# Two stages of a six-layer network re-ordered: attention's transposes grouped, the mixer's step sizes in two halves, its first group written out on VectorE

**Profiler page.** How to read it: one execution, slowest core, us unless ns; L and a number is a source line. 1 busy time by engine, 2 the same in 40 slices (tenths; PEclk the granted TensorE clock), 3 DMA queues, 4 the chain that set the end, 5 groups by cost and what they waited for, 6 DMA issues and landing times. The chain is left out here.

```text
span 2515.6 us, 39297 instructions
## 1 busy us (share of the span) xinstructions
PE 2459.0 (98%) x14024; PEld 2024.1 (80%) x14024; DVE 1869.2 (74%) x2562; ACT 1150.3 (46%) x2725; POOL 1121.2 (45%) x927
## 2 busy tenths in 40 slices
PE   8999899999999999999999999989999999999999
PEld 5667788888888888888888887778888888888886
DVE  4798995986977968859869779556677676766675
ACT  3544343443343443334433433446566566656551
POOL 5332755546655655555466555633223223223113
PEclk9999999999999999999999999989999999999999
DMA  5100431321412303313214122111011011110100
GB/s 187 59 30 24 168 113 39 122 92 55 148 41 92 122 30 122 108 44 122 92 55 148 42 92 84 59 42 35 23 31 49 18 35 45 30 28 26 57 3 34
DMA packets 71476, 172.62 MB, mean 69 GB/s; under 512 B 9296, under 2 KB 17616, under 8 KB 62864
## 3 DMA queue, kind: packets, MB, share of 16 engines
q1 hardware_dynamic: 64304, 165.37, 19.1%
q10 hardware_dynamic: 7008, 4.98, 0.6%
HBM read 165.08 MB, written 5.24 MB: 68 GB/s over the span
## 5 line engine op out<-in xcount | busy, mean ns | idle before, releaser
L270 PE MATMUL pair<-XH,d_w_hi 128*128 128x512 f32 x1160 | 471.5, 406 | 2.9 <-DVE d_gated L1821 1.7
L271 PE MATMUL pair<-XL,d_w_hi 128*128 128x512 f32 x1160 | 459.8, 396 | 0.0
L272 PE MATMUL pair<-XH,d_w_lo 128*128 128x512 f32 x1160 | 459.3, 396 | 0.0
L1671 POOL TENSOR_TENSOR d_decay<-d_decay,d_cb 128x1024 f32<-128x1024 f32 x128 | 311.3, 2432 | 137.1 <-DVE d_decay L1798 137.1
L1798 DVE TENSOR_TENSOR_SCAN d_decay<-d_decay,m_delta 128x1024 f32<-128x1024 f32 x128 | 364.2, 2847 | 1.5 <-DVE d_dtg L1766 1.5
L1652 POOL TENSOR_TENSOR d_w_lo<-d_w,d_w_hi 128x512 fp32r<-128x512 f32 x144 | 188.7, 1312 | 266.9 <-ACT d_w_hi L1477 266.2
L270 PEld LDWEIGHTS pair<-XH,d_w_hi 128*128 128x128 f32 x1160 | 218.5, 188 | 60.3 <-issue 13.0
L1783 DVE SCALAR_TENSOR_TENSOR d_hs<-pair,d_conv,d_hs 128x1016 f32<-128x1016 f32 (+2 forms) x192 | 242.8, 1264 | 29.2 <-ACT d_hs L1502 24.7
L272 PEld LDWEIGHTS pair<-XH,d_w_lo 128*128 128x128 f32 x1160 | 218.3, 188 | 52.9
L271 PEld LDWEIGHTS pair<-XL,d_w_hi 128*128 128x128 f32 x1160 | 218.6, 188 | 47.3 <-issue 0.2
L1676 POOL TENSOR_TENSOR d_gated_lo<-d_gated,d_gated_hi 128x512 fp32r<-128x512 f32 x128 | 173.5, 1358 | 159.9 <-ACT d_gated_hi L1521 159.9
(11 more groups left out here) (305 smaller groups left out, 6085.1 us busy)
## 6 DMA issues: line engine op xcount, KB each, us to landing
d_decay<-token_decays SPq DMA_DIRECT2D x64, 1024.0 KB, 4.9
d_w<-in_L_w_groups SPq DMA_DIRECT2D x144, 256.0 KB, 2.7
e_w<-in_L_w_heads SPq DMA_DIRECT2D x80, 256.0 KB, 2.7
d_wo<-in_L_wo_groups SPq DMA_DIRECT2D x64, 256.0 KB, 4.9
e_ctx<-in_ctx_t SPq DMA_DIRECT2D x8, 512.0 KB, 9.0
context_keys<-k_out SPq DMA_DIRECT2D x9, 256.0 KB, 2.2
X<-in_x SPq DMA_DIRECT2D x8, 256.0 KB, 10.6
b_ctx<-in_ctx SPq DMA_DIRECT2D x8, 256.0 KB, 11.6
```

What stands on the lines that cost most here:

```text
L270: pe.matmul(out, wh, xh, start=first, stop=False)
L271: pe.matmul(out, wh, xl, start=False, stop=False)
L272: return pe.matmul(out, wl, xh, start=False, stop=last)
L1671: pool.tensor_tensor(r, r, GM_[:], ALU.mult).then_inc(q["scores"], 1)
```

**Timings so far.**

| what | value |
|---|---|
| median of 3 runs | 2518.42 us |
| the profiled execution's own time | 2517.3 us |
| its span | 2515.6 us |
| TensorE busy (PE) | 2459.0 us, 98% |
| VectorE (DVE) | 1869.2 us, 74% |
| ScalarE (ACT) | 1150.3 us, 46% |
| GpSimd (POOL) | 1121.2 us, 45% |
| granted TensorE clock, mean | 0.992 |
| PE busy, granted clock, 260 to 280 us (the mixer's first group) | 14.82 of 20 us, 0.91 |
| PE busy, granted clock, 1640 to 1660 us (attention begins) | 14.96 of 20 us, 0.75 |
| PE busy, 1800 to 2200 us (attention's steps) | 398.93 of 400 us |
| PE busy, 2440 to 2460 us (attention ends) | 18.11 of 20 us |

**Task.**

```python
# fourth layer, the mixer
proj = einsum('bsd,ed->bse', x, in_proj_w)          # gate | hBC | dt
hBC = silu(causal_conv(hBC, conv_w, 4 taps) + conv_b)
hs, Bm, Cm = split(hBC)
dt = clip(softplus(dt + dt_bias), 0, 100)           # the step sizes, one per token and head
A_dt = dt * -exp(A_log)
L = exp(segsum(A_dt))                               # decays between the tokens of a sequence
Y = einsum(Cm, Bm, L, hs * dt) + hs * D
y = group_rms_norm(Y * silu(gate)) * norm_w
x = layernorm(x + y @ out_proj_w.T)
# fifth layer, cross-attention on concat(context, x)
q, k, v = rms_norm(x @ Wq), rms_norm(kv @ Wk), kv @ Wv
x = layernorm(x + softmax(q k^T / sqrt(128)) v @ Wo)
# sixth layer
x = layernorm(x + x @ kernel + bias + lora(x))
```

**Change tried.** Three parts. (1) Step sizes: each operation of the chain handles 512 tokens instead of 1024, twice, interleaved with the first convolutions; the decays are stored in two transfers. (2) On VectorE the mixer's first group is written out ahead of the loop, with the first scan of decays before the mask of the scores, and with the turned tile's product before the second tile's scans. (3) In attention the three groups of transposes stand directly behind one another, on all engines the step is re-ordered to fit, and the last steps (the drain) are ordered anew.

```diff
-    def exp(self, act):
-        act.wait_ge(q["u"], 2)
-        act.activation(self.N[:], self.U[:], ACT.Abs).then_inc(q["abs"], 1)
-        act.wait_ge(q["abs"], 1)
-        act.activation(self.EX[:], self.N[:], ACT.Exp, scale=-1.0).then_inc(q["exp"], 1)
+    def exp(self, act, h):
+        q, t = self.q, self.half(h)
+        act.wait_ge(q["u"], h + 1)
+        act.activation(self.N[:, t], self.U[:, t], ACT.Abs).then_inc(q["abs"], 1)
+        act.wait_ge(q["abs"], h + 1)
+        act.activation(self.EX[:, t], self.N[:, t], ACT.Exp, scale=-1.0).then_inc(q["exp"], 1)
...
 # ScalarE, ahead of the mixer's groups
+                steps.exp(act, 0)
                 evac(0, 0, (0,))
-                steps.exp(act)
+                steps.log(act, 0)
+                steps.exp(act, 1)
                 evac(0, 0, (1,))
                 w_hi(0, 3)
-                steps.log(act)
+                steps.log(act, 1)
+                steps.decay(act, 0)
                 evac(0, 1)
+                steps.decay(act, 1)
                 w_hi(0, 4)
-                steps.decay(act)
                 evac(0, 2)
...
 # VectorE, ahead of the mixer's groups
                 steps.biased(v, 0)
+                steps.one(v, 0)
                 conv(0, 0, (0,))
                 steps.biased(v, 1)
-                steps.one(v)
+                steps.rest(v, 0)
+                steps.ratio(v, 0)
+                steps.one(v, 1)
+                steps.clip(v, 0)
                 conv(0, 0, (1,))
-                steps.rest(v)
-                steps.steps(v)
-                conv(0, 1, (0,))
-                steps.copied(v)
-                conv(0, 1, (1,))
+                steps.rest(v, 1)
+                steps.ratio(v, 1)
+                steps.clip(v, 1)
+                conv(0, 1)
+                steps.copied(v, 0)
+                steps.copied(v, 1)
                 v.wait_ge(steps.q["copied"], 2)
                 token_table(0)
                 conv(0, 2)
+                v.wait_ge(steps.q["delta"], 1)
+                decay(0, 0, 0)
                 v.wait_ge(steps.q["mask"], 2)
                 cb_mask(0)
-                v.wait_ge(steps.q["delta"], 1)
-                decay(0, 0, 0)
                 decay(0, 0, 1)
                 v.wait_ge(q["tok_par"], START + 1)
-                with v.Fori(0, GM - 1) as g:
+                xdt(0, 0)
+                conv(0, hs_item(1))
+                decay(0, 1, 0)
+                gated(0, 0)
+                decay(0, 1, 1)
+                xdt(0, 1)
+                conv(0, hs_item(2))
+                decay(0, 2, 0)
+                decay(0, 2, 1)
+                group(0, begun=2)
+                with v.Fori(1, GM - 1) as g:
                     group(g)
...
 # TensorE, attention
                 project_kv(2)
-                turn_probs(0)
+                project_q(2)
                 score(1)
-                project_q(2)
-                turn_k(2)
                 for n in range(U - 3):
+                    turn_k(n + 2)
+                    turn_probs(n)
+                    turn_q(n + 2)
+                    if n:
+                        out(n - 1)
+                    project_kv(n + 3)
                     attend(n)
-                    turn_q(n + 2)
-                    project_kv(n + 3)
-                    turn_probs(n + 1)
+                    project_q(n + 3)
                     score(n + 2)
-                    project_q(n + 3)
-                    turn_k(n + 3)
-                    out(n)
...
 # VectorE, attention: one step
-                    o_lo(n)
+                    softmax_max(n + 1)
+                    k_lo(n + 2)
+                    probs_lo(n)
                     q_lo(n + 2)
+                    softmax_sum(n + 1)
+                    if n:
+                        acc(n - 1)
                     k_var(n + 3)
                     v_lo(n + 3)
                     k_norm(n + 3)
-                    probs_lo(n + 1)
-                    softmax_max(n + 2)
+                    o_lo(n)
                     q_copy(n + 3)
-                    softmax_sum(n + 2)
-                    k_lo(n + 3)
-                    acc(n)
                     q_var(n + 3)
...
 # TensorE, the last steps
                 out(U - 2)
                 attend(U - 1)
-                adapters_a(3)
-                turns(4, 5)
-                out(U - 1)
+                turns(4)
                 adapters_b(0)
+                out(U - 1)
+                turns(5)
                 adapters_b(1)
-                turns(6, 7)
+                turns(6)
                 low(0)
                 for b in range(NB):
                     if b + 1 < NB:
                         low(b + 1)
                     base(b)
+                    if b == 0:
+                        turns(7)
```

More of the change, by code:

```diff
@@ L1003, in __init__ @@
         self.U, self.N, self.EX, self.LN, self.Z = (at(n, i) for i, n in enumerate("u n e l z".split()))
-        self.q = sems(c, "d0_", "in_ par_in mask delta one2 w_hi w_lo x_ready u abs exp one log inverse rest ratio "
+        self.q = sems(c, "d0_", "in_ par_in mask delta one2 w_hi w_lo x_ready u abs exp one log inverse rest ratio sum "
                                 "dt rates decay cut stored turned copied")
@@ L1012, in inputs, with half, store @@
         sp.dma_start(self.m["PAR"][:], a["L1_params"]).then_inc(q["par_in"], 16)
[L1014 to L1017, removed]
+    @staticmethod
+    def half(h):
+        return slice(h * HALF, (h + 1) * HALF)
+    def store(self, sp, h):
+        sp.wait_ge(self.q["cut"], h + 1)
+        sp.dma_start(self.rows[:, self.half(h)], self.N[:, self.half(h)]).then_inc(self.q["stored"], 16)
     def project(self, pe, h, routed):
@@ L1030, in project, with turn @@
         last.then_inc(self.q["x_ready"], 1)
[L1032 to L1038, removed]
+    def turn(self, pe, h):
+        pe.wait_ge(self.q["dt"], h + 1)
+        for b in range(4 * h, 4 * h + 4):
+            last = pe.transpose(self.c.bank[2 + h][:, (b % 4) * P:(b % 4 + 1) * P],
+                                self.EX[:, b * S:(b + 1) * S], self.c.ident[:])
+        last.then_inc(self.q["turned"], 1)
     def w_hi(self, act):
@@ L1048, in rates, with log, decay @@
         act.activation(self.NA[:], self.A[:], ACT.Copy, scale=-1.0).then_inc(q["rates"], 1)
-    def exp(self, act):
-        q = self.q
-        act.wait_ge(q["u"], 2)
-        act.activation(self.N[:], self.U[:], ACT.Abs).then_inc(q["abs"], 1)
-        act.wait_ge(q["abs"], 1)
-        act.activation(self.EX[:], self.N[:], ACT.Exp, scale=-1.0).then_inc(q["exp"], 1)
[L1057 to L1068, removed]
+    def exp(self, act, h):
[4 more added lines that the diff above has]
+        act.activation(self.EX[:, t], self.N[:, t], ACT.Exp, scale=-1.0).then_inc(q["exp"], 1)
+    def log(self, act, h):
+        q, t = self.q, self.half(h)
+        act.wait_ge(q["one"], h + 1)
+        act.activation(self.LN[:, t], self.N[:, t], ACT.Ln).then_inc(q["log"], 1)
+        act.wait_ge(q["log"], h + 1)
+        act.activation(self.Z[:, t], self.LN[:, t], ACT.Exp, scale=-1.0).then_inc(q["inverse"], 1)
+    def decay(self, act, h):
+        q, t = self.q, self.half(h)
+        if h == 0:
+            act.wait_ge(q["rates"], 2)
+        act.wait_ge(q["dt"], h + 1)
+        act.activation(self.N[:, t], self.EX[:, t], ACT.Exp, scale=self.NA[:, 0:1]).then_inc(q["decay"], 1)
     def constants(self, pool):
@@ L1084, in w_lo, with cut @@
         pool.tensor_tensor(self.WL[:], self.W[:], self.WH[:].bitcast(F32), ALU.subtract).then_inc(self.q["w_lo"], 1)
-    def cut(self, pool):
-        pool.wait_ge(self.q["decay"], 1)
-        pool.memset(self.N[:].rearrange("p (b t) -> p b t", b=NB)[:, :, 0:1], 0.0).then_inc(self.q["cut"], 1)
+    def cut(self, pool, h):
+        pool.wait_ge(self.q["decay"], h + 1)
+        pool.memset(self.N[:, self.half(h)].rearrange("p (b t) -> p b t", t=S)[:, :, 0:1], 0.0).then_inc(self.q["cut"], 1)
     def biased(self, v, h):
@@ L1093, in biased @@
                         ALU.add).then_inc(self.q["u"], 1)
[L1095 to L1101, removed]
-         .then_inc(self.q["rest"], 1)
[L1104 to L1120, removed]
+    def one(self, v, h):
+        t = self.half(h)
+        v.wait_ge(self.q["exp"], h + 1)
+        v.tensor_scalar(self.N[:, t], self.EX[:, t], 1.0, None, ALU.add).then_inc(self.q["one"], 1)
+    def rest(self, v, h):
+        t = self.half(h)
+        v.wait_ge(self.q["log"], h + 1)
+        v.scalar_tensor_tensor(self.N[:, t], self.N[:, t], -1.0, self.EX[:, t], ALU.add, ALU.subtract)\
+         .then_inc(self.q["rest"], 1)
@@ new lines, in ratio, with clip @@
+    def ratio(self, v, h):
+        q, t, N, LN, Z = self.q, self.half(h), self.N, self.LN, self.Z
+        v.wait_ge(q["inverse"], h + 1)
+        v.wait_ge(q["rest"], h + 1)
+        v.tensor_tensor(Z[:, t], Z[:, t], N[:, t], ALU.mult).then_inc(q["ratio"], 1)
+        v.wait_ge(q["ratio"], 2 * h + 1)
```

(156 more changed lines are left out.)

**Effect.** About level: a run takes 0.28% less time than it did.

The kernel after took 2510.74 us, the median of 10 runs (2509.21 to 2512.0), against 2517.81 us for the kernel before (10 runs). The ratio is 0.9972, with a 95% interval from 0.9964 to 0.9981: 7.1 us, 0.28%, are gone. The profiled execution took 2512.0 us, the longest of its ten; its span is 2510.3 us. So the two traces differ by 5.3 us, where the medians differ by 7.1.

What follows compares the result with a forecast made beforehand. The prediction took TensorE to bound the kernel, busy 2459.0 of 2515.6 us. It summed 2518.4 - 5.5 (mixer) - 1 (attention's entry) - 1 (drain) to near 2511 us, 8 times in 10 between 2505 and 2517.

Steps and rivals of the forecast that it cites:

- attention's term: Attention's re-ordered step: it can win only waits, one at the loop's entry, where less work is left; minus 1 us.
- the waits that were listed: TensorE's waits in attention, 3.1 us in three places, one at the loop's entry: all that the re-ordering can win.
- That grouping the transposes saves next to nothing: Attention's three groups of transposes: no price for changing over that grouping could save; eight cost 0.79 us to the next start.
- The mixer's gain: Mixer's first group: GpSimd's two products begin some 2 to 3 us earlier, so TensorE waits less; minus 5.5 us.
- the forecast of 1 to 3: Mixer's first group: TensorE's wait of 5.18 us for GpSimd's product should shrink to 1 to 3 us.
- what the forecast took for granted: Mixer's first group: TensorE is saturated behind the wait, so the 5.5 us won there stays won.
- The drain: Attention's last steps: 1.9 us of TensorE idle from 2440 to 2460 us, counted as minus 1 us.
- The way in which it could have ended slower: Attention's steps: projection waits 0.3 us for keys' low part in 61 steps, plus 18 us, near 2530 us; slower 0.08.

**Why the time came out as predicted and its three terms did not.**

The forecast was 2511 us, in a range of 2505 to 2517, and the kernel took 2510.74 us. But the sum behind it was 5.5 us from the mixer, 1 us from attention's steps and 1 us from the drain. The traces show 3.0, 5.0 (5.6 in the steps less 0.6 given back at the entry) and minus 1.5 us. The sum held because its errors cancelled; that is luck.

**The main cause** of the measured gain is that ScalarE and VectorE now finish the parts that TensorE needs before it asks for them, in attention's short steps (11.4 us instead of 12.8, as their context keys were computed earlier and kept) and the steps behind them. From the fourth to the last turned queries, 60 steps, this is 5.6 us (745.35 to 739.73 us). It is not the grouping of the transposes. In the kernel before, with TensorE's order untouched, making the queries' parts ahead of the output's and reducing the scores ahead of the probabilities' low parts won 4.95 us in the same stretch, and that kernel took 2511.65 against 2517.58 us. The mixer adds to this by itself: with its part of the change alone the kernel took 2514.52 us against 2517.51, with attention's part alone 2514.35.

**The step that failed** in attention's term is that the re-ordering could win only the waits that were listed, 3.1 us in three places, and so about 1 us. One of these three, 1.6 us at the entry, stayed and grew to 2.2. The other two, 1.5 us together, were the visible tips of more: seven slow short steps, each 0.2 to 0.4 us too long, the two steps behind them, each 1.0 us too long, and some late steps. That is 5.0 us by the starts of the turned queries. The rest did not show as idle, since the modelled end of a matmul reaches over the next 0.2 to 0.3 us. The Trainium skill, Perfetto Trace Analysis, in the section on the Tensor Engine Instruction, says that a matmul's reported end is computed from its size and not observed; the trace agrees, with turned probabilities that "end" at 1917.23 us and a wait up to 1917.34 us that shows none.

**That grouping the transposes saves next to nothing** held. The three groups and what they add to the next pitch took 1.54 us per step apart and 1.54 us side by side. With the queries' group moved away again, behind the output product, a full step took 12.79 us, against 12.80 to 12.81.

**The mixer's gain** had its mechanism right and its size wrong: 3.0 instead of 5.5 us. GpSimd's two products of decays and scores for the first tile began 2.5 us earlier, counted from the first use of the step sizes' input, and took 6.60 us, not 8.48. TensorE's wait for them fell to 2.96 us, at the upper end of the forecast of 1 to 3. Two things took from it. The 32 small matmuls behind the wait still took 3.03 us, where the next tile's take 1.97: the clock granted from 260 to 280 us was 0.91 on average, as before, between its two levels of 1.2 and 2.4 GHz. And what was won there did not all stay won, unlike what the forecast took for granted: up to the third turned tile it was 3.4 us, at the fourth 2.25. In the order as written out, the third tile's scans come behind its convolution; GpSimd's first product for this tile waited for a scan, ran beside the next one (4.32 us instead of 2.4), and TensorE waited 1.09 us for the second. The other 0.75 us were won ahead of the first tile, where TensorE had waited 0.59 us for the step sizes. More could not be won there: in halves they were ready at 244.53 us, 2.7 us before TensorE, busy with projections, came to turn them. That ScalarE now loads its tables four times at 1.28 us, not twice, cost TensorE nothing at that point. The parts of the mixer were not run one by one, so their shares rest on the trace.

**The drain** was forecast to win 1 us and lost 1.5. The step that failed took the 1.9 us of idle there as a stock that another order empties. The new step puts 4.28 us of TensorE's work off into the drain, and TensorE's waits there, all for VectorE, grew to 0.42, 1.49 and 1.58 us where the kernel before had 0.48 and 1.32. With two pieces moved ahead, the probabilities' high parts and the adapters' low parts, the waits only moved, to 1.30 and 2.69 us, and the kernel took 2511.75 us. With the old drain and only the swaps on ScalarE and VectorE described above, the last turned queries to the last matmul took 71.21 us; with the new one 77.55, or 73.27 without the work put off. Why the waits are longer than before was not isolated.

**The way in which it could have ended slower**, a wait of 0.3 us for the keys' low part in each of 61 steps, did not occur: behind the entry no wait for it is listed, and the full steps took 12.80 to 12.81 us. VectorE made the keys' low part behind the two reductions, and the 2.88 us of the output product covered it: in one short step it was ready at 1910.03 us, 1.26 us before the projection that needed it.

**What to carry to other kernels.**

On an engine that is 98% busy, do not take the listed idle time as all that a re-ordering can win: compare the starts of the same instruction from one turn of a loop to the next, and look at the turns that are longer. When a re-ordered loop gains, first move the engines that feed the bound one, as they stand, before crediting the bound engine's own order. And time a rival by the steps in which it must act: the version with the queries turned later lost 4 us against the kernel after by a wait of its own, and only its full steps, no longer at 12.79 us, told that standing apart costs nothing.

**What the runs showed of the hardware.**

A change from products to transposes and back cost TensorE nothing that can be measured: transposes follow at 0.11 us each, the last one's successor starts 0.03 us behind it and has a pitch longer by 0.08 us, together one transpose's share. Fourteen transposes took 1.54 us in three groups apart and in one row.

GpSimd's product of decays and scores took 2.4 us where no scan was under way when it began, and VectorE's scan, which also reads two tiles, 2.3 us where no product was. Where they met, the one that began second took longer, by about what was left of the first. A product that started 0.16 us behind a scan took 4.29 us and the scan 2.28; in the kernel before, a scan that started 0.04 us behind a product took 4.50 us and the product 2.39, and one that started 1.08 us behind took 3.47. The Trainium skill, GPSIMD Engine Reference, Key points, says that GpSimd shares its interfaces to SBUF with VectorE and meets it in instructions with two SBUF inputs; the trace agrees with these numbers.

What the clock costs behind a wait differs between executions of the same instructions. From the turned step sizes to the fourth tile the mixer as before took 59.04, 59.04 and 59.06 us in three kernels, with a mean clock of 0.91 granted from 260 to 280 us, and 60.35 us in a fourth, with 0.83; TensorE's wait for GpSimd was 5.2 us in all four, and both means lie between the levels of 1.2 and 2.4 GHz. So 1 us between two profiles of one execution each is not yet a finding.
